# Gated linear attention with a gated FFN: q of rows 1 to 3 replicated by DMA through memory, the state scanned in place in PSUM

## The chip, the cores and the metric

The kernel runs on one core of one Trainium2 chip. The metric is the device time of one execution in microseconds (us). Engines are named as in the profile: PE is TensorE, DVE VectorE, ACT ScalarE, POOL GpSimd, SP the engine that issues most DMAs.

## The reference, cut to what matters

```python
q = (x @ Wq).reshape(Bb, Ll, H, Dh)          # Bb = 4 rows, Ll = 512, H = 16, Dh = 8
...
gk = (jax.nn.log_sigmoid(x @ Wgk1 @ Wgk2 + bgk2) / 16.0).reshape(Bb, Ll, H, Dh)
def step(state, inp):
    qt, kt, vt, gt = inp
    gate = jnp.exp(gt)
    state = state * gate[..., None] + vt[..., None] * kt[..., None, :]
    out_t = jnp.einsum('bhvk,bhk->bhv', state, qt)
    return (state, out_t)
...
out = (out - mu) / jnp.sqrt(var + 1e-05) * gamma + beta
out = out * jax.nn.silu(x @ Wg)
return out @ Wout
...
x = _layernorm(x + attention(x))
h = jax.nn.silu(_tlin(x, w1_w, w1_s)) * _tlin(x, w2_w, w2_s)
h = jax.nn.gelu(_tlin(h, h1_w, h1_s), approximate=False)
h = jax.nn.gelu(_tlin(h, h2_w, h2_s), approximate=False)
return _layernorm(x + _tlin(h, w3_w, w3_s))
```

The state of a head is 8 by 8 (v by k). For each of the eight k the kernel runs one scan over the 512 time steps, with the 128 pairs (head, v) in the partitions; each scan's result is multiplied with q of that head and k, and the eight products are added.

## The kernel before, in words

The batch has four rows of 512 tokens. The attention of row 0 runs in a prologue, in which all projections of all four rows are made as well. After it PE reads a flag and branches, and a software pipeline follows in which the FFN of row f runs beside the attention of row f + 1. The order on each engine is written out by hand, and semaphores are the only thing between engines.

**Attention of one row.** `outer_products` (POOL, and `outer_product` on DVE) make u = v x k with tokens in the partitions. For each k, `transpose_u(b, k)` (PE, L588) turns it into one PSUM bank, `A[2]` or `A[3]` in turn; `scan(b, k)` (DVE, L1104) runs the recurrence from that bank into one of three slots of `state` in SBUF. `replicate_q(b, k)` (PE, L572 and L573) makes the copy of q that fits: two matmuls of 512 columns with the 0/1 matrix `rep`, one for `q_hi` and one for `q_lo`, into `A[1]` or `A[0]` in turn. `read_out(b, k)` (DVE, L1115) multiplies that bank with the state into a slot of `y`. `sum_over_k` (POOL, L385) adds the first six products, `last_sums` (DVE, L1120 and L1123) the last two, and `o_acc` is finished.

**What follows o_acc.** `center_o` (L601) and `transpose_o` (L595) on PE, `apply_gate`, `o_token_stats` and `add_x` on DVE, `project_out` (L616) on PE, `x2_normalise` (DVE, L1140), and `transpose_x2` (L622). The result is the input of the row's FFN.

**FFN of one row.** `ffn_in` (L649, L654), `ffn_hidden` and `ffn_hidden_rest` for two hidden layers of four blocks each (L673, L683: four matmuls a block and part), `ffn_out_hi` and `ffn_out_rest` (L692, L699). Each value is split in a high part and a rest for PE's fp32r, so ACT writes the high part and DVE or POOL the rest (L1210, L413). `first_layer` of PE holds `ffn_in` of row b and the first transposes of row b + 1; `step` holds the hidden layers of row f, with the later transposes and replications of row f + 1 between its blocks, then `center_o`, the second hidden layer, and `first_layer`. On DVE `first_layer` and `attention_end` hold the products of `ffn_in` (`ffn_product`, L1198), the scans and the read-outs in one fixed order, and `make_x2` the rest.

**Waits around the change.** A transpose into a bank waits until the scan two before it is done (`scanned`, L586). A scan waits for its transpose, a read-out for its replication and its scan. In the prologue `rest_of_q(b)` (DVE, L1093) makes `q_lo` of each row, and `project_q` of the next row waits for it. SP's queue holds the loads of the start and the stores of the output rows.

Of the kernel before, what the change touches and what calls it, by code (L numbers as in the profile page):

```python
# [13 lines left out]


def gla_ffn_kernel(nc, x, xT0, proj, gk1T, gk2, bias, cols, Wout, w12T, hT, w3T, out):
# [9 lines left out]
    with ExitStack() as ctx:  # L39
# [18 lines left out]

# [66 lines left out]


# [4 lines left out]

# [43 lines left out]

# [43 lines left out]

# [22 lines left out]

# [18 lines left out]


# [15 lines left out]

# [15 lines left out]


# [82 lines left out]

# [9 lines left out]

# [17 lines left out]

# [10 lines left out]

# [6 lines left out]

# [7 lines left out]

# [10 lines left out]

# [6 lines left out]

# [26 lines left out]

# [11 lines left out]
        def _(pe):  # L489
            def three_passes(ps, wh, wl, mh, ml, start=True, stop=True, before_lo=None):  # L490

# [13 lines left out]

# [7 lines left out]

# [17 lines left out]

# [10 lines left out]
            def project_q(b):  # L542
                pe.wait_ge(proj_lo_ready, 3)

                if b == 1:
                    pe.wait_ge(z_log_ready, 3)
                elif b >= 2:
                    pe.wait_ge(q_lo_ready, b)
                project(b, 2, Q_BANK[b], q_ready)

            def project_g(b):

                pe.wait_ge(*((z_log_ready, 4), (kv_copied, 2 * B), (kv_copied, 2 * B - 1), (q_lo_ready, B))[b])
# [2 lines left out]
            def replicate_q(b, k):

                if k == 0:
                    if isinstance(b, int) and b == 0:
                        pe.wait_ge(q_lo_ready, 1)  # L560
                    else:
                        pe.wait_ge(x2_lo_ready, b)
                elif k == 1:
                    if isinstance(b, int) and b == 0:
                        pe.wait_ge(kv_copied, 1)
                    else:

                        pe.wait_ge(x2_ready, TILES * b)
                        pe.wait_ge(e_sum_ready, b)
                else:  # L570
                    pe.wait_ge(y_ready, DH * b + k - 1)
                nc.tensor.matmul(q_bank(b, k)[:], rep[:, k], q_hi[:, b], start=True, stop=False)  # L572
                nc.tensor.matmul(q_bank(b, k)[:], rep[:, k], q_lo[:, b], start=False, stop=True).then_inc(q_rep_ready, 1)  # L573
# [850 lines left out]
```

## Time and profile before

| | us |
|---|---|
| median of 3 runs (196.43 to 196.69) | 196.64 |
| the profiled execution, its own time | 196.71 |
| the profiled execution, span from first to last instruction | 194.9 |

| engine | busy us | share of the span |
|---|---|---|
| PE | 162.5 | 83% |
| DVE | 147.9 | 76% |
| ACT | 117.0 | 60% |
| POOL | 113.5 | 58% |

Of the profiled execution's time 1.8 us lie outside the span. The profile is read by stage: the prologue lasts to 49 us, PE's branch to 55 us, then come three pieces of some 35 us, 35 us and 33 us, in each of which a stretch with attention and FFN together is followed by one with the second hidden layer and the end of the attention. After 160 us only the FFN of row 3 is left. Shares over the whole span hide which engine is full in which stretch, so the rows below are by stretch.

### The profile page before, as it was taken

What the parts mean: (1) busy time and instruction counts of PE and PEld (TensorE: products, weight loads), DVE (VectorE), ACT (ScalarE), POOL (GpSimd) and SP (SyncE); (2) the same over time, 40 slices, a digit from 0 to 9 for tenths busy, and PEclk for the clock granted to TensorE, in tenths of its full rate; (3) what the DMA queues carried; (4) which work ended last, traced back from release to release, by engine and by line L of the source; (5) the groups of instructions that cost most, each with busy time, mean ns of one, the idle gap of its engine ahead of it and who ended that gap; (6) DMA issues with size and microseconds to landing.
All of it is one profiled execution on the core that took longest, in us unless ns stands there. A gap on an engine that the chain in (4) does not pass through costs nothing.

```text
span 194.9 us, 2750 instructions
## 1 busy us (share of the span) xinstructions
PE 162.5 (83%) x790; PEld 124.5 (64%) x790; DVE 147.9 (76%) x301; ACT 117.0 (60%) x188; POOL 113.5 (58%) x94
## 2 busy tenths in 40 slices
PE   1859988889069999899999879999996998799940
PEld 1637766669067786687778668578774876476730
DVE  1398986977637999888999997989999785703351
ACT  4534467996015745178774546667553779888723
POOL 8989599829501869585187859609684221661012
PEclk9999999999757999999999999999999999999995
DMA  3999700000000000000000001000000100000001
GB/s 122 323 414 415 251 3 0 0 2 2 3 3 0 3 2 0 0 0 5 0 0 0 0 0 54 0 0 0 0 0 3 54 2 0 0 0 29 26 3 54
DMA packets 6191, 8.65 MB, mean 44 GB/s; under 512 B 513, under 2 KB 5026, under 8 KB 5666
## 3 DMA queue, kind: packets, MB, share of 16 engines
q1 hardware_dynamic: 5602, 5.60, 8.8%
q0 software_dynamic: 576, 2.88, 3.8%
q8 instruction: 7, 0.11, 0.2%
q14 instruction: 6, 0.05, 0.1%
HBM read 7.43 MB, written 1.05 MB: 44 GB/s over the span
## 4 chain that ended last, share of the span: by engine, by line
PE 29%; DVE 15%; issue 5%; ACT 5%; POOL 4%; DVEq 1%; POOLq 0%; ACTq 0%
PE ffn L683 9%; PE ffn L673 9%; DVE state L1104 3%; PE att L588 2%; DVE y L1115 2%; DVE y L1120 2%; DVE f_lo L1210 1%; PE ffn L649 1%; DVE o_acc L1123 1%; PE att L601 1%; POOL u_tok L369 1%; PE ffn L654 1%; ACT f_hi L938 1%; ACT full L922 1%; PE att L572 1%
## 5 line engine op out<-in xcount | busy, mean ns | idle before, releaser
L413 POOL TENSOR_TENSOR f_lo<-full,f_hi 128x512 fp32r<-128x512 f32 x20 | 26.0, 1310 | 34.6 <-ACT f_hi L928 18.7
L1104 DVE TENSOR_TENSOR_SCAN state<-gate,att 128x512 f32<-128x512 f32 x32 | 38.3, 1208 | 3.0 <-PE att L588 3.0
L938 ACT ACTIVATE f_hi<-ffn,vec_cols 128x512 fp32r<-128x512 f32 x32 | 22.0, 688 | 27.5 <-PE ffn L683 27.4
L673 PE MATMUL ffn<-f_hi,h_hi 128*128 128x512 f32 x128 | 36.6, 405 | 1.6 <-ACT f_hi L928 1.3
L683 PE MATMUL ffn<-f_lo,h_hi 128*128 128x512 f32 x128 | 35.6, 399 | 0.0
L673 PEld LDWEIGHTS ffn<-f_hi,h_hi 128*128 128x128 f32 x128 | 23.5, 188 | 8.6 <-ACT f_hi L928 2.9
L1210 DVE TENSOR_TENSOR f_lo<-ffn,f_hi 128x512 fp32r<-128x512 f32 x28 | 18.8, 685 | 12.4 <-ACT ffn L941 11.4
L683 PEld LDWEIGHTS ffn<-f_lo,h_hi 128*128 128x128 f32 x128 | 23.9, 188 | 5.8 <-DVE f_lo L1210 0.4
L369 POOL TENSOR_TENSOR u_tok<-kv_tok 128x1024 f32<-128x1024 f32 (+1 forms) x12 | 27.3, 2280 | 0.5 <-issue 0.4
L385 POOL TENSOR_TENSOR o_acc<-o_acc,y 128x512 f32<-128x512 f32 x16 | 20.6, 1290 | 7.4 <-DVE y L1115 7.2
L1115 DVE TENSOR_TENSOR y<-att,state 128x512 f32<-128x512 f32 x32 | 21.1, 669 | 0.0
L588 PE MATMUL att<-ident,u_tok 128*128 128x128 f32 x128 | 19.5, 287 | 0.0
L588 PEld LDWEIGHTS att<-ident,u_tok 128*128 128x128 f32 x128 | 16.4, 149 | 3.5 <-DVE state L1104 1.2
L941 ACT ACTIVATE ffn<-ffn,vec_cols 128x512 f32<-128x512 f32 x24 | 15.9, 662 | 0.8
L572 PE MATMUL att<-q_hi,rep 128*128 128x512 f32 (+1 forms) x32 | 14.7, 460 | 0.7 <-DVE y L1115 0.7
L922 ACT ACTIVATE full<-ffn,vec_cols 128x512 f32<-128x512 f32 x16 | 11.0, 687 | 6.5 <-PE ffn L654 5.1
L649 PE MATMUL ffn<-x_hi,w_hi 128*128 128x512 f32 x32 | 14.1, 442 | 0.8 <-DVE full L1198 0.5
L654 PE MATMUL ffn<-x_lo,w_hi 128*128 128x512 f32 x32 | 13.4, 419 | 0.2 <-DVE x_lo L1191 0.2
L573 PE MATMUL att<-q_lo,rep 128*128 128x512 f32 (+1 forms) x32 | 12.9, 403 | 0.0
L1198 DVE SCALAR_TENSOR_TENSOR full<-ffn,vec_cols,full 128x512 f32<-128x512 f32 x12 | 8.8, 748 | 3.7 <-ACT full L922 3.3
L390 POOL TENSOR_TENSOR o_rstd<-o_var,half_neg 128x4 f32<-128x4 f32 x4 | 5.0, 1247 | 8.3 <-DVE o_var L1136 8.2
L421 POOL TENSOR_TENSOR h_lo<-h_raw,h_hi 128x1024 fp32r<-128x1024 f32 x4 | 9.5, 2376 | 0.0
(162 smaller groups left out, 310.5 us busy)
## 6 DMA issues: line engine op xcount, KB each, us to landing
h_raw<-in_hT SPq DMA_DIRECT2D x2, 1024.0 KB, 11.8
h_hi<-in_hT POOLq DMA_DIRECT2D x2, 1024.0 KB, 11.5
x_tok<-in_x SPq DMA_DIRECT2D x4, 256.0 KB, 5.1
out<-out_tok SPq DMA_DIRECT2D x3, 256.0 KB, 2.3
w_raw<-in_w12T SPq DMA_DIRECT2D x1, 512.0 KB, 4.6
w_hi<-in_w12T POOLq DMA_DIRECT2D x1, 512.0 KB, 8.3
xT_raw<-in_xT SPq DMA_DIRECT2D x1, 256.0 KB, 2.8
proj_raw<-in_proj SPq DMA_DIRECT2D x2, 128.0 KB, 2.4
```

Of the source, the lines that this page charges most:

```text
L369: nc.gpsimd.tensor_tensor(u_tok[:, j].rearrange("p k (h v) -> p k h v", v=DH), v_b.unsqueeze(1).to_broadcast([P, DH, HEADS, DH]), k_b.unsq ...
L385: nc.gpsimd.tensor_tensor(o_acc[:], first, y[:, k % 4], ALU.add).then_inc(summed, 1)
L413: nc.gpsimd.tensor_tensor(lo[:, o], full_block(layer, o), hi[:, o].bitcast(F32), ALU.subtract).then_inc(pool_rested, 1)
L572: nc.tensor.matmul(q_bank(b, k)[:], rep[:, k], q_hi[:, b], start=True, stop=False)
L588: last = nc.tensor.transpose(A[2 + k % 2][:, tile(j)], u_tok[:, j, k], ident[:])
L649: nc.tensor.matmul(bank[:], w12_hi[:, n, tile(o)], x2_hi[:], start=True, stop=False)
L673: nc.tensor.matmul(bank[:], h_hi[:, layer - 1, c, tile(o)], src_hi[:, c], start=(c == 0), stop=False)
L683: last = nc.tensor.matmul(out_bank(layer, o)[:], h_hi[:, layer - 1, c, tile(o)], hidden[layer - 1][1][:, c], start=False, stop=(c == OB - 1))
L938: nc.scalar.activation(hidden[layer][0][:, o], bank[:], ACT.Gelu, scale=scales[:, 1 + layer, o:o + 1]).then_inc(gelu_hi_ready, 1)
L1104: nc.vector.tensor_tensor_scan(state[:, k % 3], gate[:, b], A[2 + k % 2][:], 0.0, ALU.mult, ALU.add).then_inc(scanned, 1)
L1115: nc.vector.tensor_tensor(y[:, k % 4], q_bank(b, k)[:], state[:, k % 3], ALU.mult).then_inc(y_ready, 1)
L1210: nc.vector.tensor_tensor(lo[:, o], full_block(layer, o), hi[:, o].bitcast(F32), ALU.subtract).then_inc(dve_rested, 1)
```

## The change

For rows 1 to 3 `replicate_q` goes, and so does `rest_of_q`. ACT copies q of such a row to SBUF in full fp32 (`q_own`: row 2's in the place of `x2`, rows 1 and 3 share another place), SP stores it to a new DRAM tensor `q_rows` (256 KB a row), and SP loads it back in two halves of 1 MB each, every head's 8 KB of four k read by eight partitions, into a new tile `q_rep`. The scan writes its result into the PSUM bank that it reads; the read-out multiplies that bank with `q_rep`. `u_bank` therefore turns over three banks, `A[2]`, `A[3]`, `A[1]`, and a transpose waits until the product three before it is read out (`y_ready`), the third one for `x2_lo_ready`. `x2_normalise` of row 0 waits for the stores of q of rows 2 and 3. SP's queue gets three stores and six loads ahead of the output stores; the loads of rows 2 and 3 wait for read-outs of the row before. Row 0 is as it was, with `q_hi` and `q_lo` of one row.

```diff
-        def q_bank(b, k):
-            first_row = isinstance(b, int) and b == 0
-            return A[k % 2 if first_row else 1 - k % 2]
+        def u_bank(b, k):
+            first_row = isinstance(b, int) and b == 0
+            return A[2 + k % 2] if first_row else A[(2, 3, 1)[k % 3]]
...
+            def store_q(b):
+                sp.wait_ge(q_kept, b)
+                sp.dma_start(q_rows[b - 1].rearrange("h (k t) -> (h k) t", t=L),
+                             q_own[b - 1]).then_inc(q_stored[b - 1], 16)
+
+            def load_q_rep(b, half):
+                if b >= 2:
+                    sp.wait_ge(y_ready, DH * (b - 1) + 4 * (half + 1))
+                sp.wait_ge(q_stored[b - 1], 16)
+                heads = q_rows[b - 1][:, half * 4 * L:(half + 1) * 4 * L]
+                sp.dma_start(q_rep[:, 4 * half:4 * half + 4].rearrange("p k t -> p (k t)"),
+                             heads.unsqueeze(1).to_broadcast([HEADS, DH, 4 * L])).then_inc(q_rep_loaded[half], 16)
...
-            with sp.Fori(0, B - 1) as b:
+            store_q(1)
+            load_q_rep(1, 0)
+            load_q_rep(1, 1)
+            store_q(2)
+            store_q(3)
+            load_q_rep(2, 0)
+            load_q_rep(2, 1)
+            load_q_rep(3, 0)
+            load_q_rep(3, 1)
+            for b in range(B - 1):
                 store_out(b)
...
             def transpose_u(b, k):
...
-                else:
-                    pe.wait_ge(scanned, DH * b + k - 1)
+                elif isinstance(b, int) and b == 0:
+                    pe.wait_ge(scanned, k - 1)
+                elif k == 2:
+                    pe.wait_ge(x2_lo_ready, b)
+                else:
+                    pe.wait_ge(y_ready, DH * b + k - 2)
                 for j in range(TILES):
-                    last = nc.tensor.transpose(A[2 + k % 2][:, tile(j)], u_tok[:, j, k], ident[:])
+                    last = nc.tensor.transpose(u_bank(b, k)[:, tile(j)], u_tok[:, j, k], ident[:])
...
             def step(a, f, with_lo, follows):
                 transpose_u(a, 4)
                 ffn_hidden(f, 1, 0, with_lo)
-                replicate_q(a, 3)
                 ffn_hidden_rest(f, 1, 0)
                 transpose_u(a, 5)
-                replicate_q(a, 4)
                 ffn_hidden(f, 1, 1, with_lo)
                 transpose_u(a, 6)
-                replicate_q(a, 5)
                 ffn_hidden_rest(f, 1, 1)
                 transpose_u(a, 7)
-                replicate_q(a, 6)
                 ffn_hidden(f, 1, 2, with_lo)
-                replicate_q(a, 7)
                 ffn_hidden_rest(f, 1, 2)
...
             def round_q(b):
                 act.wait_ge(q_ready, b + 1)
-                nc.scalar.copy(q_hi[:, b], Q_BANK[b][:]).then_inc(q_hi_ready, 1)
+                if b == 0:
+                    nc.scalar.copy(q_hi[:], Q_BANK[0][:]).then_inc(q_hi_ready, 1)
+                else:
+                    if b == 3:
+                        act.wait_ge(q_stored[0], 16)
+                    nc.scalar.copy(q_own[b - 1], Q_BANK[b][:]).then_inc(q_kept, 1)
...
             def scan(b, k):
...
+                bank = u_bank(b, k)
+                if isinstance(b, int) and b == 0:
+                    if k >= 3:
+                        dve.wait_ge(y_ready, k - 2)
+                    dst = state[:, k % 3]
+                else:
+                    dst = bank[:]
+                nc.vector.tensor_tensor_scan(dst, gate[:, b], bank[:], 0.0, ALU.mult, ALU.add).then_inc(scanned, 1)
...
             def read_out(b, k):
...
+                    nc.vector.tensor_tensor(y[:, k % 4], u_bank(b, k)[:], q_rep[:, k], ALU.mult).then_inc(y_ready, 1)
...
             def x2_normalise(b):
                 dve.wait_ge(r_rstd_ready, b + 1)
-                if not (isinstance(b, int) and b == 0):
+                if isinstance(b, int) and b == 0:
+                    dve.wait_ge(q_stored[1], 16)
+                    dve.wait_ge(q_stored[2], 16)
+                else:
```

The order of the instructions moves at three places.

On PE, in `step`, from the transpose of k = 7 (L588, four matmuls) over `ffn_hidden` and `ffn_hidden_rest` of blocks 2 and 3 (L673, L683), before:

```order
L588 MATMUL att<-ident,u_tok 128x128 [waits scanned]
L588 MATMUL att<-ident,u_tok 128x128 x3
L572 MATMUL att<-q_hi,rep 128x512 [waits y_ready]
L573 MATMUL att<-q_lo,rep 128x512
L673 MATMUL ffn<-f_hi,h_hi 128x512 [waits f1_hi_ready,silu_a_ready]
L673 MATMUL ffn<-f_hi,h_hi 128x512 [waits f1_hi_ready] x3
L572 MATMUL att<-q_hi,rep 128x512 [waits y_ready]
L573 MATMUL att<-q_lo,rep 128x512
L683 MATMUL ffn<-f_lo,h_hi 128x512 [waits pool_rested] x3
L683 MATMUL ffn<-f_lo,h_hi 128x512 [waits dve_rested]
```

and with the change (L540 is the transpose, L616 and L625 the hidden layer, L551 `center_o`):

```order
L540 MATMUL att<-ident,u_tok 128x128 [waits y_ready]
L540 MATMUL att<-ident,u_tok 128x128 x3
L616 MATMUL ffn<-f_hi,h_hi 128x512 [waits f1_hi_ready,silu_a_ready]
L616 MATMUL ffn<-f_hi,h_hi 128x512 [waits f1_hi_ready] x3
L625 MATMUL ffn<-f_lo,h_hi 128x512 [waits pool_rested] x3
L625 MATMUL ffn<-f_lo,h_hi 128x512 [waits dve_rested]
L616 MATMUL ffn<-f_hi,h_hi 128x512 [waits f1_hi_ready,dve_rested,f1_ready]
...
L551 MATMUL att<-o_acc,center 128x512 [waits o_ready]
```

The replications are gone, and the transpose now waits for a read-out where it waited for a scan.

On DVE, in the prologue, around `x2_normalise` of row 0 (L1140 before, L1059 with the change) and the flag that PE branches on, before:

```order
L1341 TENSOR_SCALAR lo_any<-lo_sums 128x6 [waits lo_summed]
L1140 TENSOR_SCALAR x<-att,r_mv,r_rstd 128x128 [waits r_rstd_ready]
L1140 TENSOR_SCALAR x<-att,r_mv,r_rstd 128x128 x3
L1232 TENSOR_SCALAR lo_flag<-att 1x1 [waits lo_count_ready]
L1155 TENSOR_TENSOR x_tok<-ffn,x_tok 128x512 [waits x_loaded1,beta_part_ready,lo_flag_ready]
```

and with the change:

```order
L1247 TENSOR_SCALAR lo_any<-lo_sums 128x6 [waits lo_summed]
L1059 TENSOR_SCALAR x<-att,r_mv,r_rstd 128x128 [waits q_stored3,q_stored2,r_rstd_ready]
L1059 TENSOR_SCALAR x<-att,r_mv,r_rstd 128x128 x3
L1146 TENSOR_SCALAR lo_flag<-att 1x1 [waits lo_count_ready]
L1073 TENSOR_TENSOR x_tok<-ffn,x_tok 128x512 [waits x_loaded1,beta_part_ready,lo_flag_ready]
```

The flag, and with it PE's branch, now stands behind two DMA stores.

On SP, after the loads of the start, with the change (before, the output stores follow at once):

```order
L279 DMA q_rows<-q_kept_a 128x512 [waits q_kept]
L287 DMA q_rep<-q_rows 128x1x2048 [waits q_stored1] x2
L279 DMA q_rows<-x 128x512 [waits q_kept]
L279 DMA q_rows<-q_kept_a 128x512 [waits q_kept]
L287 DMA q_rep<-q_rows 128x1x2048 [waits q_stored2,y_ready] x2
L287 DMA q_rep<-q_rows 128x1x2048 [waits q_stored3,y_ready] x2
L292 DMA out<-out_tok 128x4x128 [waits out_ready] x3
```

The stores of rows 2 and 3 (the second and third L279) stand behind the two loads of row 1.

## Rows read from the trace of the kernel before

**Rows 1.** Windows: stretch, length, busy PE, PEld, DVE, ACT, POOL (instructions), clock, DMA, GB/s.

```profile
64.00:79.00 15.00, 13.68 (x68) 10.37 (x67) 14.79 (x18) 9.15 (x13) 12.56 (x10) 1.00 0.01 2
...
99.00:113.20 14.20, 12.46 (x63) 9.34 (x60) 13.99 (x23) 7.99 (x12) 10.27 (x9) 1.00 0.00 0
...
148.50:160.00 11.50, 11.35 (x55) 8.83 (x55) 9.54 (x40) 7.05 (x12) 3.24 (x4) 1.00 0.08 25
```

**Rows 2.** The chain that ended last, in row 2's attention: start, us, what.

```profile
104.44 0.44 PE att L588 x4
104.88 0.23 PE att L572
...
105.35 0.93 PE ffn L683 x4
```

**Rows 3.** DVE timeline, rows 1 and 2: start, us, operation, count.

```profile
71.56 0.66 DVE L1115 TENSOR_TENSOR y<-att,state 128x512 f32<-128x512 f32 x1
...
77.21 1.58 DVE L1123 TENSOR_TENSOR o_acc<-o_acc,y 128x512 f32<-128x512 f32 x1
...
105.47 0.67 DVE L1115 TENSOR_TENSOR y<-att,state 128x512 f32<-128x512 f32 x1
...
112.44 0.69 DVE L1123 TENSOR_TENSOR o_acc<-o_acc,y 128x512 f32<-128x512 f32 x1
```

**Rows 4.** PE timeline: `center_o` of rows 1 and 3, [idle before it and releaser].

```profile
78.84 1.13 PE L601 MATMUL att<-o_acc,center 128*128 128x512 f32 x2 [1.32 <-DVE o_acc L1123]
...
148.56 1.12 PE L601 MATMUL att<-o_acc,center 128*128 128x512 f32 x2 [1.76 <-DVE o_acc L1123]
```

**Rows 5.** Timeline behind PE's branch: two of PE's matmuls, DVE's first three products.

```profile
58.19 0.63 PE L573 MATMUL att<-q_lo,rep 128*128 128x512 f32 x1
...
58.61 0.63 PE L649 MATMUL ffn<-x_hi,w_hi 128*128 128x512 f32 x1
...
60.56 0.75 DVE L1198 SCALAR_TENSOR_TENSOR full<-ffn,vec_cols,full 128x512 f32<-128x512 f32 x1 [0.20 <-PE ffn L654]
...
62.13 0.75 DVE L1198 SCALAR_TENSOR_TENSOR full<-ffn,vec_cols,full 128x512 f32<-128x512 f32 x1 [0.82 <-ACT full L922]
...
63.22 0.75 DVE L1198 SCALAR_TENSOR_TENSOR full<-ffn,vec_cols,full 128x512 f32<-128x512 f32 x1 [0.34 <-ACT full L922]
```

**Rows 6.** Groups by line and form, DVE: count, busy us, mean ns, idle before.

```profile
L1198 DVE SCALAR_TENSOR_TENSOR full<-ffn,vec_cols,full 128x512 f32<-128x512 f32 x12 | 8.8, 748 | 3.7 <-ACT full L922 3.3 <-PE ffn L654 0.2
...
L1198 DVE SCALAR_TENSOR_TENSOR ffn<-ffn,vec_cols,full 128x512 f32<-128x512 f32 x4 | 3.0, 740 | 0.6 <-ACT full L922 0.6
```

**Rows 7.** Timeline of the prologue's end: q's copies (ACT), `x2_normalise` (DVE).

```profile
32.91 0.60 ACT L876 CAST q_hi<-ffn 128x512 fp32r<-128x512 f32 x1
...
43.10 0.57 ACT L876 CAST q_hi<-ffn 128x512 fp32r<-128x512 f32 x1
...
49.22 1.37 DVE L1140 TENSOR_SCALAR x<-att,r_mv,r_rstd 128x128 f32<-128x128 f32 x4 [1.04 <-POOL r_rstd L390]
```

**Rows 8.** DMA: GB/s in 40 slices; issues with count, KB each, us to landing.

```profile
GB/s 122 323 414 415 251 3 0 0 2 2 3 3 0 3 2 0 0 0 5 0 0 0 0 0 54 0 0 0 0 0 3 54 2 0 0 0 29 26 3 54
...
h_raw<-in_hT SPq DMA_DIRECT2D x2, 1024.0 KB, 11.8
...
out<-out_tok SPq DMA_DIRECT2D x3, 256.0 KB, 2.3
```

**Rows 9.** PE timeline: last matmuls before the branch, first after it.

```profile
48.57 0.44 PE L734 MATMUL att<-ones,lo_any 128*1 128x1 f32 x12
55.08 1.11 PE L622 MATMUL att<-ident,x 128*128 128x128 f32 x4 [6.07 <-issue]
```

**Rows 10.** Windows where the granted clock fell and rose; columns as in Rows 1.

```profile
50.50:51.00 0.50, 0.00 (x0) 0.00 (x0) 0.47 (x3) 0.00 (x0) 0.50 (x1) 0.84 0.00 0
...
61.00:61.50 0.50, 0.50 (x3) 0.39 (x3) 0.31 (x1) 0.16 (x1) 0.00 (x0) 0.92 0.00 0
```

**Rows 11.** DVE timeline: `add_x` of row 2 behind its wait.

```profile
119.81 1.13 DVE L1175 SCALAR_TENSOR_TENSOR att<-att,o_rstd,x_tok 128x128 f32<-128x128 f32 x4 [1.07 <-POOL o_rstd L390]
```

More of the change, by code:

```diff
@@ L72, in gla_ffn_kernel @@
         x_tok = sb("x_tok", [P, B, TILES, HID])
-        proj_raw = sb("proj_raw", [P, 4, HID])
+        proj_raw, o_acc = arena("place_o", ROW, ("proj_raw", [P, 4, HID], F32, 0), ("o_acc", [P, L], F32, 0))
         proj_hi = sb("proj_hi", [P, 5, HID], F32R)
@@ L104, in gla_ffn_kernel @@
         kv_tok = sb("kv_tok", [P, B, TILES, 2 * HID])
-        q_hi = sb("q_hi", [P, B, L], F32R)
-        q_lo = sb("q_lo", [P, B, L], F32R)
+        q_hi = sb("q_hi", [P, L], F32R)
+        q_lo = sb("q_lo", [P, L], F32R)
+        q_rep = sb("q_rep", [P, DH, L])
+        q_rows = nc.dram_tensor("q_rows", [B - 1, HEADS, DH * L], F32).ap()
         silu_g = sb("silu_g", [P, B, L])
@@ L185, in gla_ffn_kernel @@
         q_lo_ready = sem("q_lo_ready")
+        q_kept = sem("q_kept")
+        q_stored = [sem(f"q_stored{b}") for b in range(1, B)]
+        q_rep_loaded = [sem(f"q_rep_loaded{h}") for h in range(2)]
         silu_g_ready = sem("silu_g_ready")
@@ L547, in project_q, with replicate_q @@
                 elif b >= 2:
[L548 removed]
+                    pe.wait_ge(q_kept, b - 1)
                 project(b, 2, Q_BANK[b], q_ready)
             def project_g(b):
[L553 removed]
+                pe.wait_ge(*((z_log_ready, 4), (kv_copied, 2 * B), (kv_copied, 2 * B - 1), (q_kept, B - 1))[b])
                 project(b, 3, G_BANK[b], g_ready)
[L556 removed]
+            def replicate_q(k):
                 if k == 0:
[L559 to L562 removed]
+                    pe.wait_ge(q_lo_ready, 1)
                 elif k == 1:
[L564 to L569, printed above, removed]
[L570 to L573 removed]
+                    pe.wait_ge(kv_copied, 1)
+                else:
+                    pe.wait_ge(y_ready, k - 1)
+                nc.tensor.matmul(A[k % 2][:], rep[:, k], q_hi[:], start=True, stop=False)
+                nc.tensor.matmul(A[k % 2][:], rep[:, k], q_lo[:], start=False, stop=True).then_inc(q_rep_ready, 1)
             def transpose_u(b, k):
@@ L815, in _ @@
             pe.wait_ge(rep_ready, 1)
-            replicate_q(0, 0)
-            replicate_q(0, 1)
+            replicate_q(0)
+            replicate_q(1)
             transpose_x(2)
@@ L1099, in scan @@
                     dve.wait_ge(gate_ready, b + 1)
-                if k >= 3:
-                    dve.wait_ge(y_ready, DH * b + k - 2)
-                elif not (isinstance(b, int) and b == 0):
-                    dve.wait_ge(y_ready, DH * b)
-                nc.vector.tensor_tensor_scan(state[:, k % 3], gate[:, b], A[2 + k % 2][:], 0.0,
-                                             ALU.mult, ALU.add).then_inc(scanned, 1)
-            def read_out(b, k):
-                dve.wait_ge(q_rep_ready, DH * b + k + 1)
+                bank = u_bank(b, k)
[6 more added lines that the diff above has]
+                nc.vector.tensor_tensor_scan(dst, gate[:, b], bank[:], 0.0, ALU.mult, ALU.add).then_inc(scanned, 1)
+            def read_out(b, k):
+                first_row = isinstance(b, int) and b == 0
+                if first_row:
+                    dve.wait_ge(q_rep_ready, k + 1)
+                elif k % 4 == 0:
+                    dve.wait_ge(q_rep_loaded[k // 4], 16 * b)
                 dve.wait_ge(scanned, DH * b + k + 1)
@@ L1111, in read_out @@
                     dve.wait_ge(summed, (DH - 3) * b + max(k - 4, 1))
-                elif not (isinstance(b, int) and b == 0):
+                elif not first_row:
                     dve.wait_ge(summed, (DH - 3) * b)
                     dve.wait_ge(o_ready, b)
-                nc.vector.tensor_tensor(y[:, k % 4], q_bank(b, k)[:], state[:, k % 3], ALU.mult).then_inc(y_ready, 1)
+                if first_row:
+                    nc.vector.tensor_tensor(y[:, k % 4], A[k % 2][:], state[:, k % 3], ALU.mult).then_inc(y_ready, 1)
+                else:
+                    nc.vector.tensor_tensor(y[:, k % 4], u_bank(b, k)[:], q_rep[:, k], ALU.mult).then_inc(y_ready, 1)
             def last_sums(b):
```

24 lines of the change are left out of this document (9 added, 15 removed).

## The prediction

> **What bounds the kernel now.** I read the windows by stretch first. In the attention of row 1 DVE is busy 14.79 of 15.00 us, in that of row 2 13.99 of 14.20; row 3 repeats row 2 [rows 1]. PE is busy less, 13.68 and 12.46. The chain of waits nevertheless names PE there [rows 2], because each scan's last release is a transpose; the chain shows no slack, the windows do. What DVE waits for in these stretches is 0.2 us each, and that is all that a faster PE could give there. The stretch ends with `o_acc` on DVE, and PE has by then run out of work: it stands idle 1.32 us ahead of `center_o` in row 1 and 1.76 in row 3 [rows 4], row 2 like row 3. After `o_acc` PE is the full engine: 11.35 of 11.50 us in the stretch from 148.5 [rows 1].
>
> One place is different. The first matmuls behind PE's branch run at the lower clock, 0.42 us apart where the chain has 0.23 [rows 2, 5], and there DVE does wait, for its first three products: 0.20, 0.82 and 0.34, together 1.36 us [rows 5].
>
> **The sum** is made against the profiled execution's own 196.71 us; the median, 196.64, is 0.07 lower.
>
> *The replications.* 24 pairs of matmuls go, at 0.23 us each [rows 2] 3.7 us of PE a row. In rows 2 and 3 DVE covers all of it. In row 1 the pair of k = 0 stands ahead of `ffn_in` at the low clock and goes with 2 x 0.42 = 0.84 us [rows 5]. The products can move up by no more than that, and the third one by less, as its silu queues on ACT behind a cast that waits for the first product. Between 0 and 0.84 I take 0.6. It carries to the end, as DVE's and PE's work behind it is a chain: **-0.6**.
>
> *The scans.* 24 of them write PSUM where they wrote SBUF. No row shows that form. The nearest pair is one DVE operation of 128x512 that reads a PSUM bank and writes SBUF in 748 ns, and in place into that bank in 740 [rows 6]: 24 x 8 ns = **-0.2**. Upper bound: nothing in these rows is dearer for a PSUM result, so I let it end at +0.2, the same size the other way. The read-out keeps one PSUM and one SBUF input.
>
> *Three `q_lo` on DVE, ACT's three copies.* The subtractions stand where DVE next waits for PE or POOL, so nothing; if that cover were gone, it would be 2 us, three operations of a read-out's size, 0.67 [rows 3]. The copies are of the same size as the casts that they replace. Nothing.
>
> *The DMAs of row 1.* Row 1's copy ends at 32.91 + 0.60 = 33.5, the store takes 2.3 like a store of the output, so the loads start about 36. Both together are 2.1 MB; at the 414 GB/s that the loads of the start reached [rows 8] that is 5.1 us, done by 43. Row 3's copy ends at 43.67, its store at 46.0, 3.2 us before `x2_normalise` starts at 49.22 [rows 7]. Nothing, with the price if that is wrong below. The loads of rows 2 and 3 have over ten microseconds each. The output stores stand behind the last load, which is issued when row 2's read-outs are through; the first output is normalised only after that.
>
> *The transposes.* The transpose of k waits for the read-out of k - 3. In row 2 that of k = 7 waits for the read-out that ends at 105.47 + 0.67 = 106.14 [rows 3] and is done 0.44 later [rows 2], while DVE still has a scan, a read-out and the FFN's statistics ahead of the scan of k = 7. No scan waits, so nothing on DVE. But PE does. After that transpose it has four groups of 0.93 left and then nothing: 106.14 + 0.44 + 4 x 0.93 = 110.3, while `o_acc` ends at 112.44 + 0.69 = 113.1. **PE's wait grows to 2.8 us** in row 2, and in row 3, which repeats it. In row 1, from 71.56 + 0.66, PE is out of work at 76.4 and `o_acc` ends at 78.8: 2.4 us [rows 3]. A further wait of some 2 us arises ahead of the transpose of k = 4.
>
> *What these waits do to the clock.* PE's last matmuls before the branch end at 49.0 [rows 9]; within the window from 50.5 to 51.0 the granted clock falls, by its mean of 0.84 at about 50.8 [rows 10], so after 1.8 us of nothing. Waits of 1.76 us left it at 1.00 [rows 1, 4]. The new waits of 2.4, 2.8 and 2.8 us are longer than all of these. After the branch PE works again from 55.08 [rows 9], and full clock is back at about 61.1 (0.92 in its window [rows 10]): 6.0 us at half speed, a loss of at most 3.0 us of PE's work. That is the upper bound for one fall, the lower one is 0, if the clock holds. I take the middle, 1.5, because PE comes back here with dense matmuls of 512 columns, and came back there with transposes. In rows 1 and 3 PE's work after `o_acc` is the chain, and all of it counts. In row 2 DVE waits for POOL ahead of `add_x` for 1.07 us [rows 11], which covers that much: 0.4. If two of the three waits cost the clock, the mean is 2 x (1.5 + 0.4 + 1.5) / 3 = **+2.3**.
>
> The Trainium skill (TensorE: Matmul & The Clock Gate, Part 1: The HAM clock gate) says that the throttled clock is the default and that activity releases it. By that the 24 removed pairs were, beside work, what kept the clock up, and the sum is 198.2; by the waits that the trace has already covered, up to 1.76 us, it would be 195.9.
>
> Sum: 196.71 - 0.6 - 0.2 + 2.3 = **198.2 us**.
>
> **The rivals.**
>
> *The clock holds.* For it: three waits of up to 1.76 us did not move it [rows 4]. Against it: the fall after 1.8 [rows 9, 10]. Then only the gains are left: 196.71 - 0.8 = 195.9, between 195.1 (0.84 + 0.2, and the rest of DVE's 0.2 a stretch, three times) and 196.7. It decides by whether PE's 2.4 to 2.8 us are too long. This is the case on the other side, faster.
>
> *Neither.* The clock holds and row 1's 0.6 is lost at the next wait, for POOL's rests or for ACT: 196.5, no difference that a measurement of this kernel can tell (about 0.2%, 0.4 us).
>
> *The stores come late.* A load of 1 MB took 11.8 us to land at the start, beside others [rows 8]. If the two loads of row 1 took that one after the other, the third store would land near 36.2 + 23.6 + 2.3 = 62 and `x2_normalise`, the flag and PE's branch would be 12.9 us late: 208.8. It decides at 10.7 us for both loads (49.2 - 2.3 - 36.2). Against it: at the start the queues shared the DMA engines, from 24 us on they are empty [rows 8].
>
> *PE was the bound,* as the chain says [rows 2]. Then 3.7 us a row would go, but DVE's 0.2 us of waits a stretch [rows 1] cap it at 0.6 in all: it is inside the first rival.
>
> **How the numbers follow.** Forecast, the clock falls in one to three waits: 0.60. Clock holds with the gains: 0.30. Neither: 0.07. Stores late: 0.03. Of the forecast 0.04 ends faster (one fall, in row 2, covered), 0.08 within 0.2% and 0.48 slower; of the second case 0.27 faster and 0.03 within 0.2%; the third is within, the last slower. Faster 0.31, same 0.18, slower 0.51. Upper end: two falls at the full 3.0, one of them in row 2 with its cover, 195.9 + 3.0 + 1.9 = 200.8. Lower end: 195.3, in the lower part of the first rival. The forecast's own range is 196.5 to 200.8.
>
> **What would show it.** The granted clock at 0.5 behind `center_o` of row 1, 2 or 3, with L673's counterpart at twice its spacing there; at 1.00 throughout the forecast is wrong. PE's idle time ahead of `center_o` at 2.4, 2.8, 2.8; if it is still under 1.8, the step on the transposes is wrong. DVE's stretches of attention as long as before, with scans of 1.2 us; if they shrink by over 0.6, DVE was not the bound. `x2_normalise` of row 0 at 49.2, released by POOL; if a DMA releases it, the stores are late.

## The result and the profile after

The change makes the kernel slower: 201.32 us (median of 10 runs, 199.47 to 203.1) against 196.72 (10 runs, 196.31 to 197.73), a ratio of 1.0201, 95% interval 1.017 to 1.0232. The ratio rests on the seven fast runs of the ten, 199.47 to 201.54 us, and leaves out the three slow ones, 202.67 to 203.1. It amounts to 4.0 us. The forecast was 198.2, 1.5 us above the kernel before, with a range to 200.8: the direction is right, the size is not. The profiled execution is shorter than any of the ten: 198.9 us, span 197.1, mean granted clock 0.941 (0.963 before). So its trace shows 2.2 of the 4.0 us.

Windows of the changed kernel, columns as in [rows 1]. The granted clock is the share of PE's full 2.4 GHz that it was given; 0.50 is 1.2 GHz, and a change from 1.00 to 0.50 is called a fall below:

```profile
40.70:44.00 3.30, 3.30 (x11) 2.38 (x10) 2.25 (x11) 2.32 (x5) 1.69 (x2) 0.50 1.04 228
...
50.70:54.20 3.50, 0.00 (x0) 0.00 (x0) 3.26 (x8) 0.00 (x0) 2.26 (x2) 1.00 0.02 5
...
65.20:80.20 15.00, 11.20 (x49) 8.88 (x50) 14.36 (x18) 8.61 (x13) 11.91 (x10) 0.89 0.38 96
68.00:71.30 3.30, 3.30 (x11) 2.59 (x10) 3.18 (x4) 1.40 (x3) 1.72 (x2) 0.50 0.00 0
...
102.20:105.40 3.20, 3.20 (x9) 2.40 (x8) 3.20 (x4) 1.12 (x2) 1.83 (x2) 0.50 0.00 0
115.80:119.10 3.30, 3.30 (x13) 2.85 (x12) 2.90 (x12) 1.65 (x4) 2.77 (x3) 0.50 0.70 154
150.70:162.20 11.50, 11.37 (x55) 8.84 (x55) 9.41 (x39) 7.05 (x12) 3.25 (x4) 1.00 0.08 23
```

PE's work in row 1's attention went from 13.68 us to 11.20, and DVE is no longer busy throughout: 14.36 of 15.00. Four stretches show half the clock that had full clock before: one in the prologue, one each in the attention of rows 1 and 2, one behind `o_acc` of row 2.

PE timeline of the changed kernel, its waits ahead of `transpose_o` of row 0 (L546), the transpose of k = 4 (L540) and `center_o` (L551):

```profile
39.93 0.66 PE L546 MATMUL att<-ident,o_acc 128*128 128x128 f32 x4 [1.92 <-DVE o_acc L1043]
...
67.05 0.66 PE L540 MATMUL att<-ident,u_tok 128*128 128x128 f32 x4 [1.92 <-DVE y L1036]
...
80.03 1.13 PE L551 MATMUL att<-o_acc,center 128*128 128x512 f32 x2 [1.95 <-DVE o_acc L1043]
...
101.43 0.66 PE L540 MATMUL att<-ident,u_tok 128*128 128x128 f32 x4 [1.93 <-DVE y L1036]
...
114.85 1.23 PE L551 MATMUL att<-o_acc,center 128*128 128x512 f32 x2 [2.41 <-DVE o_acc L1043]
...
137.86 0.66 PE L540 MATMUL att<-ident,u_tok 128*128 128x128 f32 x4 [1.92 <-DVE y L1036]
...
150.74 1.12 PE L551 MATMUL att<-o_acc,center 128*128 128x512 f32 x2 [2.58 <-DVE o_acc L1043]
```

Each of the four slow stretches begins within a microsecond of the start of a row here, behind the wait. The waits at 80.03, 137.86 and 150.74, 1.95, 1.92 and 2.58 us long, left the clock up in this execution. Where [rows 4] had 1.32 and 1.76 there is now 1.95 and 2.58, and the three waits at k = 4 are new. Row 0's wait is not; the kernel before has it with 1.78 us, and its clock stays up there:

```profile
39.88 0.66 PE L595 MATMUL att<-ident,o_acc 128*128 128x128 f32 x4 [1.78 <-DVE o_acc L1123]
```

DVE timeline of the changed kernel: `o_acc` of the four rows (L1043), `x2_normalise` (L1059), the first three products (L1114), a scan (L1019):

```profile
39.18 0.69 DVE L1043 TENSOR_TENSOR o_acc<-o_acc,y 128x512 f32<-128x512 f32 x1
...
50.90 1.36 DVE L1059 TENSOR_SCALAR x<-att,r_mv,r_rstd 128x128 f32<-128x128 f32 x4 [1.05 <-POOL r_rstd L360]
...
61.79 1.43 DVE L1114 SCALAR_TENSOR_TENSOR full<-ffn,vec_cols,full 128x512 f32<-128x512 f32 x2
63.87 0.75 DVE L1114 SCALAR_TENSOR_TENSOR full<-ffn,vec_cols,full 128x512 f32<-128x512 f32 x1 [0.66 <-ACT full L848]
...
71.61 1.23 DVE L1019 TENSOR_TENSOR_SCAN att<-gate,att 128x512 f32<-128x512 f32 x1 [0.44 <-PE att L540]
...
78.41 1.57 DVE L1043 TENSOR_TENSOR o_acc<-o_acc,y 128x512 f32<-128x512 f32 x1
...
114.10 0.69 DVE L1043 TENSOR_TENSOR o_acc<-o_acc,y 128x512 f32<-128x512 f32 x1
...
150.00 0.69 DVE L1043 TENSOR_TENSOR o_acc<-o_acc,y 128x512 f32<-128x512 f32 x1
```

The same for the kernel before, `o_acc` of rows 0 and 3 (the others are in [rows 3]):

```profile
39.13 0.69 DVE L1123 TENSOR_TENSOR o_acc<-o_acc,y 128x512 f32<-128x512 f32 x1
...
147.82 0.69 DVE L1123 TENSOR_TENSOR o_acc<-o_acc,y 128x512 f32<-128x512 f32 x1
```

With [rows 3, 7] these rows divide the 2.2 us between the two spans:

| stretch (start to start) | before | after | difference | what lies in it |
|---|---|---|---|---|
| program start to `o_acc` of row 0 | 39.13 | 39.18 | +0.05 | |
| to `x2_normalise` of row 0 | 10.09 | 11.72 | +1.63 | slow stretch at 40.7 |
| to `o_acc` of row 1 | 27.99 | 27.51 | -0.48 | first products wait 0.70 less, PE's gap at the branch 0.18 shorter; slow stretch at 68.0, a scan waits 0.44 |
| to `o_acc` of row 2 | 35.23 | 35.69 | +0.46 | slow stretch at 102.2 |
| to `o_acc` of row 3 | 35.38 | 35.90 | +0.52 | slow stretch at 115.8 |
| to the end of the span | 47.08 | 47.10 | +0.02 | |

Groups by line of the changed kernel, count, busy us, mean ns:

```profile
L1019 DVE TENSOR_TENSOR_SCAN att<-gate,att 128x512 f32<-128x512 f32 x24 | 28.9, 1215 | 1.3 <-PE att L540 1.3
L1036 DVE TENSOR_TENSOR y<-att,q_rep 128x512 f32<-128x512 f32 x24 | 15.9, 673 | 0.0
...
L1019 DVE TENSOR_TENSOR_SCAN state<-gate,att 128x512 f32<-128x512 f32 x8 | 9.6, 1213 | 2.5 <-PE att L540 2.5
```

A scan that writes PSUM takes 1215 ns, one that writes SBUF in the same execution 1213: no price and no gain.

The page's DMA rows of the changed kernel, answering to [rows 8]:

```profile
GB/s 127 325 416 410 231 3 8 183 224 173 3 3 0 0 76 145 201 8 2 0 0 83 130 213 53 0 0 0 3 0 0 53 0 0 2 3 27 28 0 53
...
q_rep<-q_rows SPq DMA_DIRECT2D x6, 1024.0 KB, 7.4
```

### The profile page after: what moved, and what is told of

It is laid out like the page before. It is cut to its first block, busy times and chain, and to the rows that moved or that the text cites. A ratio compares the mean times of both kernels' runs of the same rounds, so it can differ in the third digit from the quotient of the medians.

```text
span 197.1 us, 2599 instructions
## 1 busy us (share of the span) xinstructions
PE 156.4 (79%) x742; PEld 120.0 (61%) x742; DVE 146.4 (74%) x298; ACT 117.1 (59%) x188; POOL 113.1 (57%) x94
## 4 chain that ended last, share of the span: by engine, by line
PE 47%; DVE 28%; issue 11%; ACT 9%; POOL 2%; DMA 1%; DVEq 1%; ACTq 0%; POOLq 0%
PE ffn L625 11%; PE ffn L616 11%; DVE att L1019 6%; PE att L540 3%; DVE y L1036 3%; DVE y L1040 3%; PE att L551 3%; PE att L564 2%; DVE o_acc L1043 2%; DVE full L1114 2%; DVE ffn L1114 2%; PE ffn L594 1%; ACT f_hi L861 1%; DMA xT_raw<-in_xT 1%; DVE state L1019 1%
## 5 line engine op out<-in xcount | busy, mean ns | idle before, releaser
L616 PE MATMUL ffn<-f_hi,h_hi 128*128 128x512 f32 x128 | 38.8, 424 | 1.7 <-ACT f_hi L853 1.3
L625 PE MATMUL ffn<-f_lo,h_hi 128*128 128x512 f32 x128 | 37.5, 416 | 0.0
L1019 DVE TENSOR_TENSOR_SCAN att<-gate,att 128x512 f32<-128x512 f32 x24 | 28.9, 1215 | 1.3 <-PE att L540 1.3
L616 PEld LDWEIGHTS ffn<-f_hi,h_hi 128*128 128x128 f32 x128 | 24.1, 197 | 7.6 <-ACT f_hi L853 2.0
L625 PEld LDWEIGHTS ffn<-f_lo,h_hi 128*128 128x128 f32 x128 | 24.8, 198 | 6.0 <-DVE f_lo L1125 0.4
L540 PE MATMUL att<-ident,u_tok 128*128 128x128 f32 x128 | 20.6, 294 | 6.0 <-DVE y L1036 5.8
L540 PEld LDWEIGHTS att<-ident,u_tok 128*128 128x128 f32 x128 | 17.0, 154 | 10.5 <-DVE y L1036 8.0
L1036 DVE TENSOR_TENSOR y<-att,q_rep 128x512 f32<-128x512 f32 x24 | 15.9, 673 | 0.0
L1019 DVE TENSOR_TENSOR_SCAN state<-gate,att 128x512 f32<-128x512 f32 x8 | 9.6, 1213 | 2.5 <-PE att L540 2.5
L1114 DVE SCALAR_TENSOR_TENSOR full<-ffn,vec_cols,full 128x512 f32<-128x512 f32 x12 | 8.7, 746 | 3.0 <-ACT full L848 2.8
L551 PE MATMUL att<-o_acc,center 128*128 128x512 f32 x8 | 5.2, 734 | 6.9 <-DVE o_acc L1043 6.9
```

The source lines that it names most:

```text
L540: last = nc.tensor.transpose(u_bank(b, k)[:, tile(j)], u_tok[:, j, k], ident[:])
L616: nc.tensor.matmul(bank[:], h_hi[:, layer - 1, c, tile(o)], src_hi[:, c], start=(c == 0), stop=False)
L625: last = nc.tensor.matmul(out_bank(layer, o)[:], h_hi[:, layer - 1, c, tile(o)], hidden[layer - 1][1][:, c], start=False, stop=(c == OB - 1))
L1019: nc.vector.tensor_tensor_scan(dst, gate[:, b], bank[:], 0.0, ALU.mult, ALU.add).then_inc(scanned, 1)
L1036: nc.vector.tensor_tensor(y[:, k % 4], u_bank(b, k)[:], q_rep[:, k], ALU.mult).then_inc(y_ready, 1)
L1114: nc.vector.scalar_tensor_tensor(full_block(0, o), bank[:], scales[:, 1, o:o + 1], full[:, o % SLOTS], ALU.mult, ALU.mult).then_inc(f1_rea ...
```

## The experiments

The theory: PE's granted clock falls at the waits that the removed matmuls leave behind, and that is the whole loss. Rival one: the 7 MB of added traffic. Rival two: the scans in PSUM, or the transposes that wait for a read-out, hold up DVE. Each ratio is against the kernel before, run on the same chip between the runs of the experiment. "Filling" below means matmuls of 512 columns that nobody reads.

**PE's work put back at its old places, nothing else undone.**

```diff
+            def fill(b, n, ready=None):
...
+                for _ in range(n):
+                    nc.tensor.matmul(A[0][:], rep[:, 0], (w12_hi[:, 0] if ready is None else x_hi[:, 0]),
+                                     start=True, stop=True)
...
                 transpose_u(a, 5)
+                fill(None, 2)
```

> The changed kernel, with 24 pairs of 512-column matmuls put back into PE's stream at the places where rows 1 to 3 had their replications; they multiply constants into a bank that nobody reads. Everything else of the change stays: the copies through memory, the scans in place, the transposes' waits. Theory (PE's clock falls because PE's waits grew): the falls in rows 1 and 2 go, the mean granted clock is back at 0.955 or more, 196.0 to 197.3 us. Rival one (the traffic of the stores and loads slows the rows): nothing changes, 200 to 202. Rival two (the transposes that wait for a read-out, or the scans in PSUM, delay DVE): nothing changes or PE's added work makes it worse, 200 to 203.

Measured: 197.59 us, ratio 1.0026 (0.9999 to 1.0053). With 24 pairs of useless matmuls the loss of 2% is gone; the copies through memory, the scans in place and the transposes' waits are all still there. That contradicts both rivals. The time lies 0.3 us above the range that was expected.

**PE's waits filled, and only they.**

```diff
+                fill(a, 7)
                 transpose_u(a, 4)
...
+                fill(a, 8)
                 center_o(a)
...
+            fill(0, 7, (y_ready, DH - 1))
             transpose_o(0)
```

> The changed kernel, with matmuls that nobody reads put only into the waits in which PE stands idle: 7 ahead of the transpose of k = 4, 8 ahead of center_o, in rows 1 to 3, and 7 ahead of transpose_o of row 0. Theory: no fall but the one behind the branch, 195.3 to 196.7 us, at or below the kernel before, as the 0.84 us of row 1's first pair are kept. Rivals one and two: 200 to 202, as idle time of PE costs them nothing.

Measured: 197.19 us beside 197.18 of the kernel before, ratio 1.0014 (0.9988 to 1.0041). Its windows have full clock from behind the branch to 193 us:

```profile
53.70:60.20 6.50, 3.97 (x16) 3.68 (x17) 2.32 (x4) 0.84 (x2) 0.00 (x0) 0.50 0.02 5
60.50:193.00 132.50, 119.48 (x560) 88.68 (x558) 105.93 (x230) 84.84 (x131) 70.86 (x57) 1.00 0.16 39
```

The loss is gone, as the theory wants; that it would come out below the kernel before was wrong.

**The kernel before without the pairs.**

```diff
             def replicate_q(b, k):
+                if not (isinstance(b, int) and b == 0):
+                    return
```

> The kernel before, without the 24 pairs of matmuls of rows 1 to 3; the read-outs multiply by what the bank held, so the output is not the reference's. No DMA is added, the scans still write SBUF, the transposes still wait for a scan. Theory: PE runs out of work earlier ahead of center_o (its wait grows from 1.3 to 1.8 us to over 3), its clock falls behind that wait, 198 to 202 us. Rivals one and two: at most what the pairs cost, 195.7 to 196.7.

Measured: 200.94 us, ratio 1.0181 (1.0129 to 1.0232); the change's own 1.0201 lies inside this interval. Taking work away from PE, with nothing else, costs as much as the whole change. Windows of this run, behind `center_o` of rows 1, 2 and 3:

```profile
80.00:83.40 3.40, 3.40 (x12) 2.78 (x11) 2.59 (x11) 0.00 (x0) 1.09 (x2) 0.50 0.00 0
...
114.30:120.80 6.50, 5.71 (x17) 4.19 (x17) 4.91 (x20) 1.66 (x4) 4.07 (x4) 0.50 0.13 36
151.70:155.00 3.30, 2.80 (x7) 1.66 (x8) 2.25 (x9) 0.72 (x2) 1.22 (x2) 0.50 0.00 0
```

Behind `center_o` of row 2 the clock is down for twice as long as in the other rows. `o_acc` of rows 2 and 3 on DVE show the price: 37.11 us from one to the next, where the kernel before has 35.38, so 1.73 us.

```profile
114.34 0.69 DVE L1126 TENSOR_TENSOR o_acc<-o_acc,y 128x512 f32<-128x512 f32 x1
...
151.45 0.69 DVE L1126 TENSOR_TENSOR o_acc<-o_acc,y 128x512 f32<-128x512 f32 x1
```

Here the transposes wait for scans, so there is no wait at k = 4, and PE's idle time ahead of `center_o` is 2.71 us in row 1 and 3.15 in row 2 (over 3 in both was expected):

```profile
79.15 1.29 PE L603 MATMUL att<-o_acc,center 128*128 128x512 f32 x2 [2.71 <-DVE o_acc L1126]
...
115.09 2.07 PE L603 MATMUL att<-o_acc,center 128*128 128x512 f32 x2 [3.15 <-DVE o_acc L1126]
```

**The traffic alone, added to the kernel before.** SP gets `store_q` from `q_hi` and twelve loads of 512 KB, each behind the last, into a tile of their own:

```diff
+            store_q(1)
+            for n in range(4):
+                load_q_rep(1, n)
+            store_q(2)
+            store_q(3)
```

> The kernel before, with the three stores and, in pieces of 512 KB, the loads of the replicated q added at the times of the changed kernel, into a tile that nobody reads; PE still replicates. Theory: the same as before, 196.4 to 197.3 us. Rival one: 199 to 203. Rival two says nothing of it: 196.4 to 197.3.

Measured: 198.83 us, ratio 1.0086 (1.0058 to 1.0114): a miss for the theory, and just short of the rival's range. The trace says where: from `o_acc` to `o_acc` rows 2 and 3 take 35.26 and 35.39 us, as before (35.23 and 35.38), but PE comes late out of the branch. Window and PE timeline of this run:

```profile
50.30:57.50 7.20, 0.00 (x0) 0.00 (x0) 2.94 (x8) 0.00 (x0) 1.70 (x1) 0.64 0.51 148
```

```profile
57.55 1.11 PE L649 MATMUL att<-ident,x 128*128 128x128 f32 x4 [7.82 <-issue]
```

PE's gap at the branch is 7.82 us where [rows 9] have 6.07, and 148 GB/s move in it: the small loads, one behind the other, and the two stores behind them reach into it. In the changed kernel the gap is 5.89 us and nothing moves there (slices 11 and 12 of its row above, 3 GB/s). So this price belongs to the experiment's own arrangement. Why PE comes late out of the branch beside this traffic was not tried.

**The changed kernel without the traffic.**

```diff
-                elif k % 4 == 0:
-                    dve.wait_ge(q_rep_loaded[k // 4], 16 * b)
...
-                    nc.vector.tensor_tensor(y[:, k % 4], u_bank(b, k)[:], q_rep[:, k], ALU.mult).then_inc(y_ready, 1)
+                    nc.vector.tensor_tensor(y[:, k % 4], u_bank(b, k)[:], silu_g[:, b], ALU.mult).then_inc(y_ready, 1)
```

> The changed kernel without its stores and loads: the read-outs of rows 1 to 3 multiply by a tile that lies in SBUF anyway (silu of the gate), so the output is not the reference's; nothing else changes. Theory (PE's clock): 200 to 202.5 us, as the changed kernel. Rival one (the traffic): 197 to 198.5, the traffic's share comes back.

Measured: 201.19 us, ratio 1.0234 (1.0191 to 1.0277). Nothing comes back. Rival one is out as the cause of the loss. This run also gives the price of falls at other places. Its windows behind `center_o` of row 1, in row 3's attention and behind `center_o` of row 3, and its rows of `o_acc` on DVE:

```profile
80.40:83.70 3.30, 3.30 (x14) 2.91 (x13) 2.69 (x12) 0.00 (x0) 1.16 (x2) 0.50 0.02 5
138.40:141.70 3.30, 3.30 (x10) 2.50 (x9) 3.30 (x4) 1.24 (x3) 1.88 (x2) 0.50 0.03 5
152.10:155.40 3.30, 3.30 (x13) 2.92 (x12) 2.77 (x12) 1.65 (x4) 0.92 (x3) 0.50 0.00 0
```

```profile
77.71 1.56 DVE L1030 TENSOR_TENSOR o_acc<-o_acc,y 128x512 f32<-128x512 f32 x1
...
114.48 0.69 DVE L1030 TENSOR_TENSOR o_acc<-o_acc,y 128x512 f32<-128x512 f32 x1
...
150.33 0.69 DVE L1030 TENSOR_TENSOR o_acc<-o_acc,y 128x512 f32<-128x512 f32 x1
```

Row 1 to row 2 takes 36.77 us for 35.23: +1.54 for the fall behind `center_o` of row 1. Row 2 to row 3 takes 35.85 for 35.38: +0.47 for a fall at k = 4. From there to the end of its span of 199.0 it is 48.67 for 47.08: +1.59 for the fall behind `center_o` of row 3.

**One place filled at a time** (the first, second or third of the edits above).

> The changed kernel with matmuls that nobody reads in one of the three places only: 7 ahead of the transpose of k = 4 in rows 1 to 3. Theory: the falls behind that wait go, those behind center_o and of the prologue stay; if each place costs about the same, 198 to 200 us, some 1 to 2 us below the changed kernel. If the waits ahead of k = 4 were harmless: 200.5 to 202, as the changed kernel.

> The same with 8 matmuls ahead of center_o in rows 1 to 3 only. Theory of the prediction, in which these waits alone carried the cost: 196.5 to 198, nearly all comes back. If the waits ahead of k = 4 carry as much: 198.5 to 200.5, and the profile shows falls there.

> The same with 7 matmuls ahead of transpose_o of row 0 only. The wait there is 1.78 us before and 1.92 after, so the change hardly made it: 200 to 202 us, at most 0.7 below the changed kernel; if the fall of the prologue belongs to the change, 199 to 200.

Measured: the waits at k = 4 filled, 199.39 us, ratio 1.0128 (1.0093 to 1.0163); those ahead of `center_o`, 198.47, 1.0065 (1.0031 to 1.0099); row 0's, 199.87, 1.0141 (1.0109 to 1.0173). The first lies in its expected range. The second lies just below the range that was given for falls at k = 4, and above the one in which `center_o` alone carried the cost; the third is a miss for the theory, and lies where it would if row 0's fall belonged to the change. The first two ratios lie below the changed kernel's interval (1.017 to 1.0232), the waits ahead of `center_o` taking away the most; row 0's interval just touches it. With the waits ahead of `center_o` filled the rest sits at k = 4, as its windows show (rows 1 and 2, behind the transposes at 67.13 and 101.54), while the wait ahead of `center_o` in between leaves no trace on the clock:

```profile
67.60:70.90 3.30, 3.30 (x10) 2.62 (x9) 3.30 (x5) 1.43 (x2) 2.19 (x2) 0.50 0.00 0
80.00:83.40 3.40, 3.26 (x19) 2.52 (x20) 2.57 (x8) 0.00 (x0) 2.08 (x1) 1.00 0.98 224
101.70:105.00 3.30, 3.30 (x11) 2.71 (x11) 3.30 (x5) 1.73 (x2) 2.02 (x2) 0.50 0.00 0
```

The run with row 0's wait filled shows one thing more, `x2_normalise` of row 0 on DVE:

```profile
49.91 1.37 DVE L1070 TENSOR_SCALAR x<-att,r_mv,r_rstd 128x128 f32<-128x128 f32 x4 [1.38 <-DMA q_rows<-q_kept_a]
```

It waits for the store of row 3's q, and not for POOL: 10.39 us from `o_acc` of row 0 (39.52), where the kernel before has 10.09. So the third store can come late, here by 0.3 us.

**The state back in SBUF.**

```diff
-                    dst = bank[:]
+                dst = state[:, k % 3]
...
-                    nc.vector.tensor_tensor(y[:, k % 4], u_bank(b, k)[:], q_rep[:, k], ALU.mult).then_inc(y_ready, 1)
+                    nc.vector.tensor_tensor(y[:, k % 4], state[:, k % 3], q_rep[:, k], ALU.mult).then_inc(y_ready, 1)
```

> The changed kernel with one half of the change undone: the scans of rows 1 to 3 write the three tiles of state in SBUF again, the read-out multiplies a tile of SBUF by a tile of SBUF, and a transpose waits for the scan of k - 3 in place of its read-out. The copies through memory stay. Theory (PE's clock): the wait ahead of the transpose of k = 4 goes, since the scan of k = 1 is done by then, and PE's whole spare time of the row collects ahead of center_o, 4 us or more; falls there and none at k = 4, 198 to 201 us. Rival two (the scan in PSUM, or DVE held by the transposes): DVE's rows get shorter by as much as the change had cost, 196 to 197.5. What the read-out takes without a PSUM input is open: 0.67 us with one.

Measured: 211.71 us, ratio 1.0735 (1.0697 to 1.0773), outside every expectation. The read-outs are most of the reason. Groups by line of this run, then two of them on DVE's timeline and what POOL does meanwhile:

```profile
L1035 DVE TENSOR_TENSOR y<-state,q_rep 128x512 f32<-128x512 f32 x24 | 25.1, 1054 | 0.0
```

```profile
61.30 0.67 DVE L1035 TENSOR_TENSOR y<-state,q_rep 128x512 f32<-128x512 f32 x1
...
66.41 1.45 DVE L1035 TENSOR_TENSOR y<-state,q_rep 128x512 f32<-128x512 f32 x1
```

```profile
63.36 3.95 POOL L382 TENSOR_TENSOR f_lo<-full,f_hi 128x512 fp32r<-128x512 f32 x3 [10.74 <-DVE full L1113]
```

With two SBUF inputs a read-out takes 0.67 us while POOL is idle and 1.45 beside POOL's subtractions; on average 1054 ns for 673, 24 x 0.38 = 9.1 us of the 14.9 by which this run is above the kernel before (196.84). The Trainium skill (SBUF — State Buffer, Who interferes with whom) states that a DVE instruction with two SBUF inputs contends with a GpSimd instruction that reads SBUF; these rows agree. So the two halves of this change belong together: beside POOL's work the copy of q can lie in SBUF at no cost to DVE only because the scan's result stays in PSUM. The scan in place, which rival two blamed, is what keeps DVE's time.

**Half the filling.** `fill(a, 4)`, `fill(a, 4)` and `fill(0, 4, ...)` at the three places.

> The changed kernel with 4 matmuls that nobody reads in each of the three places instead of 7, 8 and 7: they leave waits of about 1.0 us ahead of the transpose of k = 4, 1.2 to 1.7 ahead of center_o and 1.0 in row 0, none longer than the 1.78 us that the kernel before has in row 0. Theory: no fall but the one behind the branch, 196.3 to 198 us. If the clock asks for PE to be busy nearly throughout: 198.5 to 201.

Measured: 196.61 us, ratio 0.9977 (0.9954 to 1.0001). PE's waits in its timeline, row 2 at k = 4 and ahead of `center_o`, and row 3's:

```profile
101.03 0.65 PE L550 MATMUL att<-ident,u_tok 128*128 128x128 f32 x4 [0.99 <-DVE y L1049]
...
113.94 1.13 PE L561 MATMUL att<-o_acc,center 128*128 128x512 f32 x2 [1.69 <-DVE o_acc L1056]
...
149.30 1.12 PE L561 MATMUL att<-o_acc,center 128*128 128x512 f32 x2 [1.70 <-DVE o_acc L1056]
```

In the traced execution the clock stays up from behind the branch to 193.6 us:

```profile
60.80:193.60 132.80, 114.76 (x539) 84.80 (x538) 106.03 (x230) 85.05 (x131) 70.87 (x57) 1.00 0.16 39
```

The waits need not be filled up, only shortened.

**The branch too, and the same for the kernel before.** Seven more matmuls ahead of PE's wait for the flag; the other run puts those and row 0's into the kernel before.

```diff
+            fill_flag(7)
             pe.wait_ge(lo_flag_ready, 1)
```

> The changed kernel with the matmuls that nobody reads in all three places, and 7 more ahead of PE's wait for the flag, behind count_lo, which shorten PE's silence ahead of the branch from about 6 us to about 4.4. Theory: the clock still falls behind the branch, if 4.4 us of silence are enough for it: 196.5 to 197.8, as without them; if they are not, PE starts row 1 at full clock, DVE's waits for the first products go, and it takes 195 to 196.3, faster than both kernels. The rivals say nothing of it: 200 to 202.

> The kernel before, with 7 matmuls that nobody reads ahead of its wait for the flag and 7 ahead of transpose_o of row 0, as the changed kernel had them in the run e7_fill_flag; its replications stay on PE. If the copies through memory are worth nothing once PE's waits are filled: 195.5 to 196.8 us, with e7_fill_flag within 0.3%. If they gain what the prediction gave them: 0.8 us above e7_fill_flag's ratio of 0.999, so a ratio of 1.003.

Measured: 196.65 us, ratio 0.999 (0.9969 to 1.0011), and for the kernel before 197.03, ratio 1.0011 (0.9989 to 1.0033). Both are the same as the kernel before within their intervals. The clock still falls at the branch. What the copies through memory gain by themselves stays open: 1.0011 lies between the 0.999 of the other run, which no gain would give, and the 1.003 of a gain of 0.8 us, and its interval holds both. No version here is shown to beat the kernel before; the best is the changed kernel with half the filling, at most 0.5% below it and perhaps not at all.

## Why the prediction was right or wrong

*What bounds the kernel* was right: DVE does in the attention. With the clock held up (half the filling), row 1 to row 2 and row 2 to row 3 take what they took before, although PE has less to do: 16 matmuls a row are gone and 8 were put in. `o_acc` of rows 1, 2 and 3 in that run start at 77.98, 113.19 and 148.55: 35.21 and 35.36 us for 35.23 and 35.38.

*The replications, -0.6.* DVE's waits for the first three products fell from 1.36 us [rows 5] to 0.66, so 0.70. But this gain hangs on the clock. In the run with PE's work put back the pair stands ahead of `ffn_in` as before, and the waits are 0.58 us; there full clock was back by 60.6, 3.7 us after PE's first matmul behind the branch (56.90). In the kernel before PE worked 6.0 us at the lower clock [rows 9, 10]. So by these two traces the pair costs 0.6 to 0.7 only in an execution in which the clock comes back that late.

*The scans, -0.2:* nothing, 1215 ns for 1213. *`q_lo` and the copies:* nothing, as said; without the fall in row 0 the stretch from its `o_acc` to `x2_normalise` takes 10.07 us with half the filling (40.60 to 50.67), and 10.09 before. *The DMAs:* no cost in the profiled execution, but not by the rate that was taken. The loads moved 183 to 224 GB/s, not 414; the median of the six landed in 7.4 us, and row 2's store behind the loads of row 1 took 10.8 us to land, not 2.3. `x2_normalise` of row 0 is 1.68 us late, and its releaser is POOL, not a DMA: the fall in the prologue explains it. But the margin of 3.2 us for the third store was not there. In the trace with only row 0's wait filled, the store came 0.3 us late.

*The transposes.* No scan was to wait. In the execution profiled the scan at 71.61 waits 0.44 us and its like in row 2 0.42, where PE is at half speed behind the wait at k = 4; row 3, without a fall there, has no such wait. PE's waits ahead of `center_o` were put at 2.4, 2.8 and 2.8 us and are 1.95, 2.41 and 2.58; where the clock did not fall at k = 4 ahead of them, as in rows 1 and 2 of the run without traffic, they are 2.14 and 2.58.

*The clock, +2.3,* is the step that failed. The mechanism was right: waits of PE grew, its clock fell there, and that is the loss. The number of falls and their places were wrong. The prediction priced three waits, those ahead of `center_o`; in the traces of the changed kernel and of the run without traffic the clock fell at seven. First, it named the wait ahead of the transpose of k = 4, "some 2 us", and gave it no price; it measures 1.92, and the clock fell there in rows 1 and 2, at about 0.45 us each. Second, row 0's wait ahead of `transpose_o` was not looked at. It is 1.78 us long before and 1.92 after the change, and the fall there costs 1.63. Third, two of the three waits ahead of `center_o` were let fall in every execution, where it differs from one to the next. In the profiled one only row 2's did, 0.52 us where 2.3 were forecast. So it is luck that this execution, 198.9 us, ends so near the 198.2.

Taken one by one, three falls behind `center_o` (1.54 + 0.52 + 1.59), three at k = 4 (1.4) and one in row 0 (1.63) come to 6.7 us; less 0.7 that is 202.7 us, an estimate from these rows. The run without traffic, whose falls are of the same kind, reaches 202.87, and the range should have gone as far. That the longer runs have more of these falls is argued, not shown, as only one run is traced; it fits that four of the seven on which the ratio rests had a mean granted clock below its 0.941, down to 0.924.

The price of one fall was right where the clock was down for some 3.3 us: 1.54, 1.59 and 0.52 us for the 1.5, 1.5 and 0.4 that were put. It was too low for row 2 of the run without the pairs, 1.73 us. And the middle between 0 and 3.0 owes something to luck. Its reason, dense matmuls instead of transposes, is not shown: behind the branch PE came back with the same transposes and had full clock 6.0 us later in one trace and 3.7 in another. Nor was the 1.8 us without work that was read at the branch a fixed limit. In the changed kernel PE did nothing there from 50.7 to 54.2 with the clock at 1.00, 3.5 us.

The Trainium skill (TensorE: Matmul & The Clock Gate, Part 1: The HAM clock gate), which the prediction weighed, states that the throttled state is the default and that activity releases it. The run without the pairs agrees: 1.0181 for work taken away.

*Open:* how much of the fall in row 0 belongs to the change. Its wait is 0.14 us longer than before. Of the six profiles of the changed kernel and its variants that leave that wait alone, two have the fall; the three of the kernel before and its variants with 1.78 and 1.83 us have none. Filling it went with a ratio of 1.0141 for 1.0201, and the two intervals just touch. On the other side, the run with PE's work put back leaves that wait (1.89 us) as it is and loses at most 0.53%, where one such fall in every execution would be 0.83%. So the fall in row 0 does not come every time.
